# Another order of the same operations on four engines in six local attention layers

### What does this kernel compute?

```python
def attn_layer(x, Wqkv, qs, ksc, Wo):
    q, k, v = split_heads(x @ Wqkv)
    q = l2norm(q) * qs
    k = l2norm(k) * ksc
    q = q * cos * scale + rotate_half(q) * sin * scale
    k = k * cos * inv + rotate_half(k) * sin * inv
    return merge_heads(local_attention(q, k, v)) @ Wo      # softmax(8 q k + band) v
def ffn_layer(x, g, bln, W1, b1, W2, b2):
    xn = (x - mu) / jnp.sqrt(var + 1e-05) * g + bln
    a, gate = jnp.split(xn @ W1 + b1, 2, -1)
    return a * jax.nn.gelu(gate, approximate=False) @ W2 + b2
for i in range(DEPTH):                                     # DEPTH = 6
    x = attn_layer(shift_tokens(x), Wqkv[i], ...) + x
    x = ffn_layer(shift_tokens(x), ln_g[i], ...) + x
```

### Which lines change?

The sequences of TensorE, ScalarE, GpSimd and VectorE for a pair are put in another order. The operations, their shapes, their buffers and their waits stay as they are. Where the sequence of a pair is cut also moves (TensorE's, for one, now begins with the second turned half of an odd step), which by itself changes no order. Taken cyclically, what differs is:

- TensorE: the query norms of step 2p + 1 come right after its key product, ahead of the turned probabilities of step 2p - 1; the first scores of step 2p ahead of the attention of step 2p - 1; the key norms of step 2p + 1 ahead of the output of step 2p - 1, no longer between centring and variance; the second turned half of step 2p ahead of the down product, and the first attention half behind it.
- ScalarE: the logarithm and root of the key norms ahead of the feed-forward's square, variance logarithm and root; the copy of the probabilities ahead of all three GELUs; some copies and squares moved.
- GpSimd: the next layer's tables behind the keys' sines of an odd step; in an odd step the queries are rotated ahead of the addition of the keys.
- VectorE: small exchanges.

```diff
--- before.py
+++ after.py
@@ -1918,12 +1918,36 @@
         ff_down = bank(1)[:, 2 * BT:3 * BT]
 
         def local_pair_pe(pe, p):
+            if is_step(2 * p - 3):
+                turned_pe(pe, 2 * p - 3, 1)
             if is_step(2 * p - 2):
-                attend_pe(pe, 2 * p - 2, 0)
+                scores_pe(pe, 2 * p - 2, 0)
+            if is_step(2 * p - 3):
+                attend_pe(pe, 2 * p - 3, 0)
+                attend_pe(pe, 2 * p - 3, 1)
+            if is_step(2 * p - 1):
+                key_norms_pe(pe, 2 * p - 1)
+            if is_step(2 * p - 3):
+                output_pe(pe, 2 * p - 3)
+            if is_step(2 * p - 2):
+                scores_pe(pe, 2 * p - 2, 1)
+            if is_block(p - 2):
+                ff_centre_pe(pe, p - 2)
+                ff_variance_pe(pe, p - 2)
+            if is_step(2 * p - 1):
+                values_pe(pe, 2 * p - 1)
+            if is_step(2 * p - 2):
+                turned_pe(pe, 2 * p - 2, 0)
+            if is_block(p - 2):
+                ff_up_pe(pe, p - 2)
+            if is_step(2 * p - 1):
+                scores_pe(pe, 2 * p - 1, 0)
+            if is_step(2 * p - 2):
+                turned_pe(pe, 2 * p - 2, 1)
             if is_block(p - 2):
                 ff_down_pe(pe, p - 2)
             if is_step(2 * p - 2):
-                turned_pe(pe, 2 * p - 2, 1)
+                attend_pe(pe, 2 * p - 2, 0)
             if is_step(2 * p - 1):
                 scores_pe(pe, 2 * p - 1, 1)
             if is_step(2 * p):
@@ -1936,41 +1960,15 @@
                 values_pe(pe, 2 * p)
             if is_step(2 * p - 1):
                 turned_pe(pe, 2 * p - 1, 0)
+            if is_step(2 * p + 1):
+                query_pe(pe, 2 * p + 1)
             if is_step(2 * p):
                 key_norms_pe(pe, 2 * p)
-            if is_step(2 * p + 1):
-                query_pe(pe, 2 * p + 1)
             if is_step(2 * p - 2):
                 output_pe(pe, 2 * p - 2)
             if is_step(2 * p + 1):
                 key_pe(pe, 2 * p + 1)
-            if is_step(2 * p - 1):
-                turned_pe(pe, 2 * p - 1, 1)
-                attend_pe(pe, 2 * p - 1, 0)
-            if is_step(2 * p):
-                scores_pe(pe, 2 * p, 0)
-            if is_step(2 * p - 1):
-                attend_pe(pe, 2 * p - 1, 1)
-            if is_step(2 * p + 1):
                 query_norms_pe(pe, 2 * p + 1)
-            if is_step(2 * p - 1):
-                output_pe(pe, 2 * p - 1)
-            if is_step(2 * p):
-                scores_pe(pe, 2 * p, 1)
-            if is_block(p - 1):
-                ff_centre_pe(pe, p - 1)
-            if is_step(2 * p + 1):
-                key_norms_pe(pe, 2 * p + 1)
-            if is_block(p - 1):
-                ff_variance_pe(pe, p - 1)
-            if is_step(2 * p + 1):
-                values_pe(pe, 2 * p + 1)
-            if is_step(2 * p):
-                turned_pe(pe, 2 * p, 0)
-            if is_block(p - 1):
-                ff_up_pe(pe, p - 1)
-            if is_step(2 * p + 1):
-                scores_pe(pe, 2 * p + 1, 0)
 
         def local_pe(pe):
             ln_pe(pe, x, LN_LOCAL, 1, S)
@@ -2087,71 +2085,69 @@
                 kept(nc.scalar.copy, e // 2 + 1, e % 2)
 
         def local_pair_act(act, p):
-            if is_step(2 * p + 1):
-                query_squares_act(act, 2 * p + 1)
+            if is_step(2 * p):
+                logk_act(act, 2 * p)
+            if is_step(2 * p - 1):
+                probs_act(act, 2 * p - 1, 0)
             if is_step(2 * p):
                 rootk_act(act, 2 * p)
             if is_step(2 * p + 1):
                 key_squares_act(act, 2 * p + 1)
+                logq_act(act, 2 * p + 1)
             if is_step(2 * p - 1):
                 probs_act(act, 2 * p - 1, 1)
+            if is_step(2 * p + 1):
+                rootq_act(act, 2 * p + 1)
+            if is_step(2 * p - 1):
                 outputs_act(act, 2 * p - 1, 0)
-            if is_step(2 * p):
-                values_act(act, 2 * p)
-            if is_step(2 * p - 1):
                 outputs_act(act, 2 * p - 1, 1)
-            if is_step(2 * p + 1):
-                logq_act(act, 2 * p + 1)
             if is_step(2 * p):
                 exp_act(act, 2 * p, 0)
+            if is_step(2 * p + 1):
+                logk_act(act, 2 * p + 1)
             if is_block(p - 1):
                 ff_kept_act(act, p - 1)
             if is_step(2 * p + 1):
-                rootq_act(act, 2 * p + 1)
+                rootk_act(act, 2 * p + 1)
             if is_block(p - 1):
                 ff_square_act(act, p - 1)
-            if is_step(2 * p + 1):
-                logk_act(act, 2 * p + 1)
-            if is_block(p - 1):
                 ff_log_act(act, p - 1)
                 ff_root_act(act, p - 1)
-            if is_step(2 * p + 1):
-                rootk_act(act, 2 * p + 1)
             if is_step(2 * p):
                 exp_act(act, 2 * p, 1)
             if is_block(p - 1):
                 ff_gelu_table_act(act)
-                ff_gelu_act(act, p - 1, 0)
-                ff_gelu_act(act, p - 1, 1)
             if is_step(2 * p):
                 probs_act(act, 2 * p, 0)
             if is_block(p - 1):
+                ff_gelu_act(act, p - 1, 0)
+                ff_gelu_act(act, p - 1, 1)
                 ff_gelu_act(act, p - 1, 2)
                 exp_table_act(act)
             if is_step(2 * p + 1):
                 exp_act(act, 2 * p + 1, 0)
             if is_block(p - 1):
                 next_kept_act(act, p - 1)
+            if is_step(2 * p):
+                probs_act(act, 2 * p, 1)
             if is_step(2 * p + 1):
                 values_act(act, 2 * p + 1)
-            if is_step(2 * p):
-                probs_act(act, 2 * p, 1)
             if is_step(2 * p + 2):
                 query_squares_act(act, 2 * p + 2)
+            if is_step(2 * p):
+                outputs_act(act, 2 * p, 0)
+            if is_step(2 * p + 2):
                 key_squares_act(act, 2 * p + 2)
             if is_step(2 * p):
-                outputs_act(act, 2 * p, 0)
                 outputs_act(act, 2 * p, 1)
-            if is_step(2 * p + 2):
-                logq_act(act, 2 * p + 2)
             if is_step(2 * p + 1):
                 exp_act(act, 2 * p + 1, 1)
             if is_step(2 * p + 2):
+                logq_act(act, 2 * p + 2)
                 rootq_act(act, 2 * p + 2)
-            if is_step(2 * p + 1):
-                probs_act(act, 2 * p + 1, 0)
-            if is_step(2 * p + 2):
-                logk_act(act, 2 * p + 2)
+                values_act(act, 2 * p + 2)
+            if is_step(2 * p + 3):
+                query_squares_act(act, 2 * p + 3)
 
         def local_act(act):
             ln_act(act, LN_LOCAL, 1, S)
@@ -2206,19 +2202,20 @@
                 tables_pool(pool, e // 2 + 1, e % 2)
 
         def local_pair_pool(pool, p):
-            if is_step(2 * p - 3):
-                sin_queries_pool(pool, 2 * p - 3)
-            if is_block(p - 3):
-                next_tables_pool(pool, p - 3)
-            if is_step(2 * p - 3):
-                sin_keys_pool(pool, 2 * p - 3)
-                add_keys_pool(pool, 2 * p - 3)
-                rotate_queries_pool(pool, 2 * p - 3)
             if is_step(2 * p - 2):
-                sin_queries_pool(pool, 2 * p - 2)
-                sin_keys_pool(pool, 2 * p - 2)
-                add_keys_pool(pool, 2 * p - 2)
                 rotate_queries_pool(pool, 2 * p - 2)
+            if is_step(2 * p - 1):
+                sin_queries_pool(pool, 2 * p - 1)
+                sin_keys_pool(pool, 2 * p - 1)
+            if is_block(p - 2):
+                next_tables_pool(pool, p - 2)
+            if is_step(2 * p - 1):
+                rotate_queries_pool(pool, 2 * p - 1)
+                add_keys_pool(pool, 2 * p - 1)
+            if is_step(2 * p):
+                sin_queries_pool(pool, 2 * p)
+                sin_keys_pool(pool, 2 * p)
+                add_keys_pool(pool, 2 * p)
 
         def local_pool(pool):
             pool.wait_ge(sem("lo_zeroed"), 1)
@@ -2337,9 +2334,9 @@
                 centre_dve(dve, 2 * p - 1, 1)
             if is_step(2 * p):
                 swap_queries_dve(dve, 2 * p)
+                cos_queries_dve(dve, 2 * p)
                 swap_keys_dve(dve, 2 * p)
                 cos_keys_dve(dve, 2 * p)
-                cos_queries_dve(dve, 2 * p)
                 add_queries_dve(dve, 2 * p)
             if is_step(2 * p - 1):
                 sum_dve(dve, 2 * p - 1, 1)
@@ -2356,24 +2353,25 @@
                 centre_dve(dve, 2 * p, 0)
             if is_step(2 * p + 1):
                 cos_queries_dve(dve, 2 * p + 1)
+            if is_step(2 * p):
+                sum_dve(dve, 2 * p, 0)
             if is_block(p - 1):
                 ff_residual_dve(dve, p - 1)
                 ff_shifted_dve(dve, p - 1)
-            if is_step(2 * p):
-                sum_dve(dve, 2 * p, 0)
```

(7 more changed lines are left out.)

### What did one profiled run look like?

How to read it: one execution, slowest core, us unless ns; L and a number is a source line. 1 busy time by engine, 2 the same in 40 slices (tenths; PEclk the granted TensorE clock), 3 DMA queues, 4 the chain that set the end, 5 groups by cost and what they waited for, 6 DMA issues and landing times.

```text
span 850.1 us, 13375 instructions; the slowest of 8 cores (847.5 to 850.1 us)
## 1 busy us (share of the span) xinstructions
PE 645.2 (76%) x4843; PEld 399.1 (47%) x4846; DVE 588.2 (69%) x1247; ACT 482.1 (57%) x827; POOL 297.3 (35%) x255
## 2 busy tenths in 40 slices
PE   5698898969950017557798744689999999999995
PEld 2455343534320014225455311357777777767774
DVE  2677364864258885786467277378888888888883
ACT  3367637601360015466689264157777778777774
POOL 0456000481220000420556022155665554444550
PEclk9689999989985559688889876599999999999997
DMA  7286000000101000000000110220321414141010
GB/s 199 69 277 217 1 0 0 1 0 1 50 13 29 16 3 1 0 1 0 1 1 2 64 61 0 85 79 17 128 67 59 136 30 152 32 164 32 24 31 22
DMA packets 13280, 43.93 MB, mean 52 GB/s; under 512 B 3888, under 2 KB 5280, under 8 KB 10912
## 3 DMA queue, kind: packets, MB, share of 16 engines
q1 hardware_dynamic: 11088, 31.56, 11.9%
q10 hardware_dynamic: 2128, 11.52, 4.0%
HBM read 33.06 MB, written 0.13 MB: 39 GB/s over the span
## 4 chain that ended last, share of the span: by engine, by line
PE 57%; DVE 23%; ACT 12%; issue 5%; POOL 1%; DMA 1%; ACTq 0%; DVEq 0%; SPq 0%
PE ps L1756 5%; PE ps L357 4%; PE ps L1820 3%; PE ps L1855 3%; PE ps L364 3%; PE ps L1792 2%; PE ps L1880 2%; PE ps L1903 2%; PE ps L1848 2%; PE ps L1800 2%; PE ps L1860 2%; PE ps L249 2%; DVE big L1043 2%; PE ps L252 2%; PE ps L1228 2%
## 5 line engine op out<-in xcount | busy, mean ns | idle before, releaser
L469 POOL TENSOR_TENSOR scratch<-scratch,small 128x1024 f32<-128x1024 f32 x32 | 60.9, 1904 | 47.3 <-DVE small L524 47.3
L2182 POOL TENSOR_TENSOR scratch<-big 128x512 f32<-128x512 f32 x24 | 35.9, 1496 | 102.2 <-issue 92.9
L269 DVE TENSOR_TENSOR xn<-ps,scratch 128x512 f32<-128x512 f32 (+1 forms) x33 | 22.5, 683 | 47.0 <-ACT scratch L264 46.9
L1277 POOL TENSOR_TENSOR scratch<-constants,small 128x512 f32<-128x512 f32 x8 | 9.6, 1227 | 126.3 <-DVE small L1395 104.4
L1756 PE MATMUL ps<-big 128*128 128x128 f32 x384 | 51.5, 284 | 2.2 <-ACT big L1998 2.2
L1756 PEld LDWEIGHTS ps<-big 128*128 128x128 f32 x384 | 48.2, 197 | 9.9 <-issue 8.6
L259 ACT ACTIVATE scratch<-ps 128x512 f32<-128x512 f32 (+1 forms) x34 | 19.6, 577 | 58.4 <-PE ps L249 58.3
L524 DVE TENSOR_REDUCE small<-scratch 128x16 f32<-128x1024 f32 x32 | 39.0, 1218 | 16.3 <-ACT scratch L447 13.9
L357 PE MATMUL ps<-constants,scratch 128*128 128x128 f32 x256 | 40.1, 307 | 11.1 <-ACT scratch L418 9.2
L413 ACT ACTIVATE big<-ps 128x1024 f32<-128x1024 f32 x32 | 32.8, 1024 | 23.3 <-PE ps L357 23.2
L2202 POOL TENSOR_TENSOR big<-scratch 128x512 f32<-128x512 f32 x24 | 37.0, 1542 | 24.7 <-DVE scratch L2286 24.7
(11 more groups left out here) (394 smaller groups left out, 1930.4 us busy)
## 6 DMA issues: line engine op xcount, KB each, us to landing
big<-local_attn ACTq DMA_DIRECT2D x4, 2050.0 KB, 10.5
big<-fside SPq DMA_DIRECT2D x8, 1024.0 KB, 6.6
xn<-y SPq DMA_DIRECT2D x24, 192.0 KB, 2.6
big<-local_attn SPq DMA_DIRECT2D x2, 2050.0 KB, 10.8
big<-y SPq DMA_DIRECT2D x24, 128.0 KB, 2.3
big<-local_ffn ACTq DMA_DIRECT2D x4, 537.5 KB, 4.4
weights<-weights_d SPq DMA_DIRECT2D x1, 2100.5 KB, 13.1
constants<-constants_d SPq DMA_DIRECT2D x1, 1356.5 KB, 11.2
```

Of the source, the lines that this page charges most:

```text
L469: nc.gpsimd.tensor_tensor(by_head(prob[j % 3]), by_head(prob[j % 3]), per_head(mx[j % 2]), ALU.subtract)\
L2182: nc.gpsimd.tensor_tensor(by_pair(uq), by_pair(q_sw), shared_table(1, blk), ALU.mult).then_inc(sem("lo_uq"), 1)
```

### How fast was the old version?

| | us |
|---|---|
| median of 3 runs | 851.59 (851.52 to 852.18) |
| the profiled execution | 851.93 |
| its span, slowest core | 850.1 (cores 847.5 to 850.1) |
| busy in the span: TensorE matmul | 645.2 (76%) |
| VectorE | 588.2 (69%) |
| ScalarE | 482.1 (57%) |
| GpSimd | 297.3 (35%) |
| chain that ended last: TensorE, VectorE, ScalarE | 57%, 23%, 12% |

### What was expected?

TensorE was taken to bound the local layers, so only its idle time could be won. The layer norm part gained nothing of note; the attention wait gave 12 x 0.2 = 2.4 us, making 849.2 us, between 844.5 and 854.5.

### Faster or slower?

Run time went up by 1.7%.

The change makes the kernel slower: 866.12 us median (864.74 to 866.45, 4 runs) against 851.56, ratio 1.0167 with a 95% interval of 1.0149 to 1.0184. The forecast was 849.2 us, between 844.5 and 854.5. Times and ratios here leave out three executions in which one die showed a lower granted clock (0.75 to 0.85 in place of 0.88) and which took 25 to 76 us longer.

What follows compares the result with a forecast made beforehand.

Steps and rivals of the forecast that it cites:

- TensorE bounds the layers, and the most to be won is its idle time: Local layers: TensorE busy 29.11 of 30 us; two waits, 0.84 us a block, 10 us in twelve, at most.
- The chain from centring to the feed-forward's first product shrinks from 3.57 to 3.0 us: Layer norm chain: keys' norm product and logarithm no longer stand in the way, so 3.57 us becomes 3.0 us.
- The variance product waits 0.4 us bare, 0.2 us stay ahead of the first product: TensorE, layer norm: 0.4 us idle for the square, 0.2 us left before the first product; nothing of note gained.
- The wait ahead of the even step's attention goes, 0.2 us a block won: TensorE, L1820: probabilities copied before the GELUs, attention after feed-forward's last product; the wait goes, about 0.2 us a block.
- The other side: the later addition of the keys delays the odd step's scores, 855 us: GpSimd adds keys late: 0.3 us at odd scores, 0.2 at variance product, 6 us less 2.4; slower given 0.24.

Runs made afterwards that it cites:

- the two swaps: Kernel after, with keys added ahead of the query rotation (GpSimd, odd steps) and key norms' root ahead of the probabilities' copy (ScalarE): 853.69 us, ratio 1.0023.

### Why was the prediction wrong?

The kernel went from 851.6 to 866.1 us where 849.2 was forecast, and the main cause is that the new order lets two VectorE operations meet a running GpSimd operation once a block and wait for its end. The rotation of the even step's keys took 1.56 us in place of 0.69 and held the scores back; the affine (the layer norm's scale and shift) ahead of the feed-forward's first product took up to 0.85 us in place of 0.35. With one pair of calls swapped for each of the two, and every other part of the new order kept, the block went from 24.60 to 23.54 us (23.52 before the change) and the kernel to 853.69 us: the two swaps bring back 12.4 of the 14.6 us, part of it in the start of the layers.

The prediction's steps:

- *TensorE bounds the layers, and the most to be won is its idle time.* The first half holds: TensorE is busy for 23.01 of a block's 24.60 us, with the granted clock at 1.00 before and after in the steady part. The second half is too narrow. Over eight whole blocks with the same products TensorE's idle went from 0.94 to 1.59 us a block, and its busy time from 22.59 to 23.01: a new order also changes how closely the products follow each other.
- *The chain from centring to the feed-forward's first product shrinks from 3.57 to 3.0 us.* This step failed. It measured 3.48 us (686.32 to 689.80). The order of TensorE and ScalarE in it is as forecast, but the affine was taken at its length before, 0.36 us; it took 0.85, because GpSimd's addition of the keys ran from 688.03 to 689.61. With that addition moved back ahead of the query rotation the affine took 0.35 us, the chain 2.97 us, which is the estimate, and the kernel 860.74 us. So the estimate had everything but the meeting with GpSimd.
- *The variance product waits 0.4 us bare, 0.2 us stay ahead of the first product.* The first measured 0.37 us, as forecast, and costs nothing by itself in the kernel after: with the value product put in that gap the block stayed at 24.60 us, since GpSimd sets when the affine ends. The second stayed at 0.61 us in place of 0.2.
- *The wait ahead of the even step's attention goes, 0.2 us a block won.* It went, but TensorE's weight load for the feed-forward's last product, now ahead of it, waits up to 0.33 us for the gated product: that product begins 0.71 us after the turned half ahead of it (692.27 to 692.98), where before an attention product began 0.53 us after one (696.92 to 697.45). Some 0.2 us come back there by these rows. Even with both pairs of calls swapped nothing is left of the gain: a block is 23.54 us against 23.52, its idle 0.26 us less and its busy time 0.27 us more.
- *The other side: the later addition of the keys delays the odd step's scores, 855 us.* The right pair of calls, with the wrong mechanism and too small a price. The odd step's scores have no wait (691.20 us, straight after the first products). The pair costs through the affine, 0.43 us a block.
- *Not in the sum at all:* the even step's scores. This step failed too, and it is the larger: 0.63 us a block, put at nothing. In the even step the diff puts TensorE's key norms behind a query product and ScalarE's copy of the probabilities between the logarithm and the root of the key norms; the list of the change names neither. The rotation of the keys was issued 0.25 us after GpSimd had begun its next product, and took 0.87 us longer. With the root alone moved back ahead of the copy it came 0.07 us before that product and the kernel took 858.75 us; one wait added on GpSimd, nothing moved, brought 866.1 to 858.8 us.

The common fault is that every row's duration was taken as fixed, and a new order as only a new set of waits. The trace of the kernel before already showed otherwise. Its timeline:

```profile
695.38 1.60 POOL L2202 TENSOR_TENSOR big<-scratch 128x512 f32<-128x512 f32 x1
696.63 0.91 DVE L2294 TENSOR_TENSOR big<-scratch 128x512 f32<-128x512 f32 x1
696.95 1.72 POOL L2182 TENSOR_TENSOR scratch<-big 128x512 f32<-128x512 f32 x1
```

The rotation of the keys (L2294) takes 0.91 us there and 0.68 at 682.68, and it ends at 697.54, 0.56 us after the GpSimd operation that was running (696.98); the next GpSimd operation, queued behind, stretches to 1.72 us. The copy ahead of the centring (L2304) takes 0.60 us at 678.63 and ends 0.08 us after GpSimd's addition of the keys (679.15); in the kernel after it takes 0.23 us, so there the new order took a meeting away. Durations of one shape that differ in this way are waits, and a change of order can lengthen them.

The Trainium skill's page "SBUF — State Buffer", section "SBUF: two separate sides", calls the pair of ports that VectorE and GpSimd share an exclusive lock: a VectorE operation in a two-port mode and a GpSimd operation, or one with two SBUF inputs and a GpSimd operation that reads SBUF, block each other for a whole instruction, and whichever starts first has it. The trace agrees: the rotation, with two SBUF inputs, ends 0.55 us after the GpSimd operation that it met, which reads SBUF. By which of the two conditions the affine is held, no run here shows. The operations that read PSUM in the same stretch do not stretch: the cosine product of the queries (L2271) takes 0.67 to 0.68 us with GpSimd running or not.

The start of the local layers stays partly open. With both pairs of calls swapped the kernel is still 1.9 us slower than before, and there it takes 41.3 us to the first block's feed-forward where it took 39.2. TensorE waits 1.51 us for a product that waited 0.24 us before, and its granted clock reads 0.87 and 0.79 in two stretches of 5 us that read 1.00 before, but which exchange brings the waits was not tried.

### What carries over to other kernels?

Before a reorder is costed, look for one shape with two durations: if VectorE's SBUF-to-SBUF rows end a fixed time after a GpSimd row, they wait for it, and their place in time against GpSimd is part of the order. Such a wait shows as busy time, and the engine behind it shows "issue". Where it falls on the critical chain, hold the GpSimd operation back with a wait, if it has slack, or bring the VectorE operation ahead of it.

### What did the runs show of the hardware that was not expected?

- Some VectorE operations whose inputs lie in SBUF, issued while GpSimd runs, ended a fixed time after GpSimd's end: 0.55 us for 128x512 products and sums (1.56 and 1.48 us long in place of 0.69), 0.41 us for the 128x384 product that normalises the softmax (0.78 in place of 0.55), 0.08 to 0.09 us for the 128x128 affine. An estimate from the first two: 128 columns fewer end 0.14 us sooner, so 512 columns are worth some 0.56 us, and nearly the whole pass over the data lies behind GpSimd's end. The cost hangs on who is first: 0.25 us too late cost the rotation 0.87 us, and 0.07 us early cost GpSimd's product 0.5 us (1.76 for 1.26).
- The sum in the softmax, a reduction from SBUF (L2245), took 0.54 to 0.55 us whether GpSimd was running or not.
